# Constant-tile products on TensorE in the first stage, and new instruction orders on all engines

**Profiler page.** How to read it: one execution, slowest core, us unless ns; L and a number is a source line. 1 busy time by engine, 2 the same in 40 slices (tenths; PEclk the granted TensorE clock), 3 DMA queues, 4 the chain that set the end, 5 groups by cost and what they waited for, 6 DMA issues and landing times.

```text
span 336.7 us, 6761 instructions
## 1 busy us (share of the span) xinstructions
PE 320.5 (95%) x2412; PEld 279.8 (83%) x2412; DVE 241.9 (72%) x578; ACT 188.2 (56%) x493; POOL 105.6 (31%) x229
## 2 busy tenths in 40 slices
PE   4965999999999999999999999999999999999995
PEld 2734899988999998888887878887788789999995
DVE  2587965795697599578756687857777557777864
ACT  2457796343413435377766867448765804567640
POOL 1144311200202071687557474347434500100000
PEclk9967799999999999999999999999999999999999
DMA  6999960000000200015400000000000000010001
GB/s 190 276 309 275 360 229 0 3 0 2 1 2 0 58 23 2 0 44 126 109 13 1 2 1 2 2 0 3 0 3 0 3 0 2 0 34 16 18 23 39
DMA packets 14958, 18.27 MB, mean 54 GB/s; under 512 B 5836, under 2 KB 11405, under 8 KB 14798
## 3 DMA queue, kind: packets, MB, share of 16 engines
q1 hardware_dynamic: 14926, 17.85, 18.4%
HBM read 16.80 MB, written 1.05 MB: 53 GB/s over the span
## 4 chain that ended last, share of the span: by engine, by line
PE 88%; DVE 5%; POOL 2%; ACT 2%; issue 1%; DMA 1%; SPq 0%; POOLq 0%; ACTq 0%
PE bank L1443 31%; PE bank L1640 9%; PE bank L1659 9%; PE bank L1669 8%; PE bank L1627 8%; PE bank L1590 6%; PE bank L1722 3%; PE bank L1460 2%; PE bank L1550 2%; PE bank L1725 2%; PE bank L1709 2%; PE bank L1473 1%; PE bank L1527 1%; PE bank L1513 1%; PE bank L1467 1%
## 5 line engine op out<-in xcount | busy, mean ns | idle before, releaser
L430 POOL TENSOR_SCALAR P<-P,rowrcp 128x256 f32<-128x256 f32 x128 | 59.6, 485 | 60.6 <-DVE rowrcp L1072 60.3
L617 ACT ACTIVATE P<-bank,negmax 128x256 f32<-128x256 f32 x128 | 58.9, 481 | 16.5 <-DVE negmax L1076 8.2
L1076 DVE TENSOR_REDUCE negmax<-bank 128x4 f32<-128x1024 f32 x32 | 38.7, 1215 | 4.5 <-PE bank L1627 4.0
L1443 PE MATMUL bank<-XH,WH 128*128 128x256 f32 x128 | 38.6, 302 | 0.0
L1443 PE MATMUL bank<-XH,WL 128*128 128x256 f32 x128 | 36.5, 286 | 0.0
L1443 PE MATMUL bank<-XL,WH 128*128 128x256 f32 x128 | 36.5, 285 | 0.0
L1640 PE MATMUL bank<-ident,P 128*128 128x128 f32 x256 | 34.0, 276 | 0.0
L609 ACT ACTIVATE PT<-bank 128x512 f32<-128x512 f32 x32 | 19.4, 608 | 23.2 <-PE bank L1640 23.2
L1640 PEld LDWEIGHTS bank<-ident,P 128*128 128x128 f32 x256 | 28.4, 140 | 3.8 <-issue 1.5
L1659 PE MATMUL bank<-PT,KVN 128*64 128x256 f32 x256 | 31.2, 385 | 0.0
L1590 PE MATMUL bank<-wd,hb 128*128 128x256 f32 x128 | 28.7, 381 | 0.7 <-DVE hb L1010 0.7
(11 more groups left out here) (145 smaller groups left out, 780.1 us busy)
## 6 DMA issues: line engine op xcount, KB each, us to landing
stage<-in_wgu SPq DMA_DIRECT2D x4, 512.0 KB, 11.1
woT<-in_woT SPq DMA_DIRECT2D x4, 512.0 KB, 9.8
wq<-in_wq SPq DMA_DIRECT2D x4, 512.0 KB, 13.8
kcqT<-in_kcqT SPq DMA_DIRECT2D x4, 384.0 KB, 11.7
stageM<-in_gup SPq DMA_DIRECT2D x16, 96.0 KB, 2.5
X<-in_x SPq DMA_DIRECT2D x4, 256.0 KB, 6.1
wd<-in_wd SPq DMA_DIRECT2D x1, 1024.0 KB, 17.5
out_x<-X SPq DMA_DIRECT2D x8, 128.0 KB, 1.7
```

The lines of the kernel that those rows point to most:

```text
L430: last = pool.tensor_scalar(Pb[u % 2][:, h, :], Pb[u % 2][:, h, :], rowrcp[:, u % 4, h:h + 1], 1.0, ALU.mult, ALU.mult)
L617: last = act.activation(Pb[u % 2][:, h, :], bank[:, 2 * (u % 2) + h // 2, (h % 2) * S:(h % 2 + 1) * S], ACT.Exp, bias=negmax[:, u % 4, h:h ...
L1076: dve.tensor_reduce(negmax[:, u % 4, :], bank[:, 2 * (u % 2):2 * (u % 2) + 2, :].rearrange("p a (h s) -> p (a h) s", h=2), AX.X, ALU.max, ...
L1443: last = pe.matmul(dst, a, m, start=(n == 0), stop=(n == 3 * len(pairs) - 1))
```

**Timings so far.**

| | before |
|---|---|
| time, median of 3 runs | 337.84 us (337.67 to 338.39) |
| profiled execution, its own time | 338.52 us |
| its span | 336.7 us |
| TensorE (PE) busy | 320.5 us, 95% |
| VectorE (DVE) busy | 241.9 us, 72% |
| ScalarE (ACT) busy | 188.2 us, 56% |
| GpSimd (POOL) busy | 105.6 us, 31% |
| mean granted TensorE clock | 0.980 |

**Computes.**

```python
# layer 0, attention: kv = ctx @ W_k.T + b_k ; out = p @ kv ; sim = out @ kv.T / 16
#   attn = softmax(rownorm(sim) * gamma + beta)            (p = layernorm(x), result is 256x256)
x = x + _L0_xattn_ref(_layernorm(x, axis=-1), ctx_512, W_k, b_k, ln_gamma, ln_beta)
# layer 0, ffn: h = silu(x @ w_gate) * (x @ w_up), 2 of every 4 kept by magnitude, then @ w_down
x = x + _L0_ffn_ref(_layernorm(x, axis=-1), w_gate, w_up, w_down)
# layer 1, attention: 16 heads, queries through Wq, w_kc_q, W_qr; keys through rope and W_kr;
#   softmax; values through w_kc_kv and Wo
x = x + _L1_xattn_ref(_layernorm(x, axis=-1), ctx_512, Wq, w_kc_q, w_kc_kv, W_qr, W_kr, Wo)
# layer 1, mixture of experts: router softmax, top 8 of 32 merged into 8 groups, gate/up/down per group
x = x + _L1_ffn_ref(_layernorm(x, axis=-1), gate_weight, gate_up_proj, down_proj, merge_groups, dominant_experts)
```

**Modification.** A tile `spare` of 128x128 is set to ones by GpSimd at its start. A new TensorE function `keep_busy` multiplies it with itself, two products a call, into a part of PSUM bank 6 that nothing reads; 15 calls stand in the first stage, seven of them ahead of everything else. The lists of calls of SyncE (the order of the loads), GpSimd, ScalarE, VectorE and TensorE are laid out anew; the set of the other calls stays the same. The diff, with the order of TensorE to the start of the feed-forward and the order of the loads; the other lists are changed in like manner all along the kernel.

```diff
+        spare = sb("spare", [P, P])
...
+        dummy_set = sem("dummy_set")
...
             ident_load()
+            gain_load()
             w_load(0)
-            gain_load()
             x_load(2)
+            x_load(3)
+            index_load()
             qr_load(0)
             kcq_load(0)
-            x_load(3)
+            qr_load(1)
+            kr_load(0)
+            wq_load(0)
             wo_load(0)
+            wo_load(1)
+            kcq_load(1)
+            kr_load(1)
+            qr_load(2)
             w_load(1)
-            qr_load(1)
-            kcq_load(1)
-            wq_load(0)
-            index_load()
-            wo_load(1)
-            kr_load(0)
             w_load(2)
...
+            pool.memset(spare[:], 1.0).then_inc(dummy_set, 1)
             link(pool.memset(half[:], -0.5))
...
+            def keep_busy(n):
+
+                if n == 0:
+                    pe.wait_ge(dummy_set, 1)
+                for _ in range(2):
+                    pe.matmul(bank[:, 6, 0:P], spare[:, :], spare[:, :], start=True, stop=True)
...
+            keep_busy(0)
+            keep_busy(1)
+            keep_busy(2)
+            keep_busy(3)
+            keep_busy(4)
+            keep_busy(5)
+            keep_busy(6)
             kv_product(0)
+            kv_product(1)
+            ln_transpose(0)
             kvT_product(0)
-            ln_transpose(0)
-            kv_product(1)
-            kvT_product(1)
+            keep_busy(7)
+            keep_busy(8)
             out_product(0)
             ln_transpose(1)
+            keep_busy(9)
             sim_product(0)
+            keep_busy(10)
+            kvT_product(1)
+            out_product(1)
+            keep_busy(11)
             fold("G0")
-            out_product(1)
+            sim_product(1)
+            ln_transpose(2)
             fold("G1")
-            ln_transpose(2)
+            keep_busy(12)
+            fold("T0")
+            out_product(2)
+            keep_busy(13)
+            ln_transpose(3)
+            fold("M0")
             fold("N0")
-            sim_product(1)
-            fold("N1")
-            out_product(2)
-            ln_transpose(3)
-            ln_transpose(4)
             sim_product(2)
             out_product(3)
-            fold("T0")
+            keep_busy(14)
+            ln_transpose(4)
+            fold("T1")
+            fold("G2")
+            fold("N1")
+            fold("N2")
             gate(0, 0)
-            fold("M0")
-            fold("G2")
-            fold("T1")
             sim_product(3)
...
```

**Forecast.** TensorE, busy from 42 us on, was taken to bound the kernel, with its half-speed time before that to win. 1.7 + 2 + 1.8 - 1 + 0.5 = 5 us off gave 332.8 us, range 329.5 to 336.8 us.

**After the run.** Faster: a run takes 3.0% less time than it did.

| | before | after |
|---|---|---|
| time, median | 338.03 us (4 runs) | 327.92 us (4 runs, 327.67 to 328.12) |
| ratio | | 0.9699, 95% interval 0.9686 to 0.9713 |
| span of the profiled execution | 336.7 us | 326.1 us |
| TensorE busy | 320.5 us | 317.9 us, 10.7 us on `spare` included |
| mean granted TensorE clock | 0.980 | 0.995 |

A forecast was written before the change was run, and what follows sets the result against it.

The forecast's parts named there:

- the kvT_product leaves the chain, 1.7 us: In the first stage, the kvT_product just ahead of out_product moves behind it, taking 1.7 us off the chain.
- The dummies bring the opening products to full speed, hold the clock later, and cost 1 us: Head products at full speed by 5 us: 2 us; stretch from 32 to 37.2 us: 1.8 us; dummies' cost: 1 us.
- Neighbours of like shape, 0.5 us: In TensorE's list, a first product is some 0.1 us longer, perhaps ten fewer: 0.5 us off.
- New waits behind 42 us could turn it slower: After 42 us, new orders open waits for ScalarE or VectorE; two could give 340 us; slower had chance 0.09.
- The term for holding the clock later with dummies: From 32 to 37.2 us, 5.2 us at clock 0.50 become about 2.6 if idle time is broken up; 1.8 counted.
- the 1 us of cost for the eight calls: Eight dummy calls outside the idle time before 5 us cost up to 0.2 to 0.4 us each, 1 us in all.

**Why the prediction was wrong.**

The prediction was 332.8 us, 5 us off, with a range down to 329.5; measured were 327.92 us, 10.1 us off. The direction held, the size did not.

**The main cause of the outcome is the new orders, not the dummies.** With every dummy taken out and all orders new the kernel took 330.14 us, about 8 of the 10.1 us. With the 15 dummy calls put into the old orders it took 335.79 us, 2.5 us off. With the order of the tail (TensorE's calls behind the 100th, from the first attention units of layer 1 on) put back to the old one and all else changed it took 330.35 us, so the tail's order gives 2.4 us. The orders of the head alone (all that comes before it) took it to 334.12 us, a ratio of 0.9871 (0.9833 to 0.9909), so 3.1 to 5.6 us; its profiled execution had the 29th call done 2.2 us later than the kernel with the new tail, whose head has the same lists, at a granted clock of 0.50 and not 0.99 from 26.8 to 32 us. By the traces before, after and without dummies the parts are 6.2 us for the head's orders (the 100th TensorE call done at 130.26 and not at 136.43 us), 2.6 us for the tail's and 1.8 us for the dummies, which is all of the 10.6 us by which the spans differ.

**The step that failed first: "the kvT_product leaves the chain, 1.7 us" was right, but was counted as all that the head's orders give.** They gave 5.7 us by the end of TensorE's 29th call. In the kernel without dummies the first similarity statistics begin at 14.55 us, where they began at 16.57 us: 2.0 us. From there on the step failed, because the prediction read the first stage as TensorE time only:
- The residual update of batch 0 begins 6.87 us behind those statistics, not 8.85. That is another 2.0 us off the chain of VectorE, GpSimd and ScalarE ahead of LayerNorm 4, and it lies where ScalarE begins the exponentials: 5.56 us behind the statistics, not 7.54. No term of the sum had it. Behind the update 0.7 us are given back.
- The wait of 3.7 us for LayerNorm 4's rows is gone, without dummies too. `sim_product(2)`, `out_product(3)` and the fold steps T0 and M0, which stood behind it, stand ahead of it in the new list, and the rows of LayerNorm 4 are ready 3.3 us earlier (28.64, not 31.92 us). The prediction had put at 1.8 us what the *dummies* would do to that place and nothing for the wait itself.
- With the wait goes the stretch at a granted clock of 0.50 behind it. From 32 to 37.2 us the clock is 1.00 in the kernel without a dummy and was 0.50 before. This agrees with the page "TensorE: Matmul & The Clock Gate" of the Trainium skill, which says in Part 1 that activity releases the throttle and idle time brings it back.

By the traces, TensorE had done its first 29 calls at 42.50 us before, at 36.78 us in the new orders without dummies, and at 35.02 us with them: 5.7 us by order, 1.8 us by dummies.

**Which order it is could be settled only in part.** With the loads put back into the old sequence (all other orders new, no dummies) the kernel took 332.42 us, 2.3 us more by the medians, 1.7 us by the ratios to the kernel before and 1.3 to 1.5 us if only runs with a like clock record are compared. TensorE stood idle for 2.9 us ahead of fold T0, whose operand landed at 27.36 us and not at 16.71 us. For the rest no single move stands. In the kernel before, ScalarE's softmax of batch 0 moved ahead made 338.79 us; the same with VectorE's list fitted to it 338.86 us; the same move of the softmax with three TensorE steps laid ahead of the wait for LayerNorm 4 made 341.69 us, as a wait of 3.7 us came back in front of `out_product(3)`. In the first two VectorE waited 1.7 us for ScalarE's split of `out_product(1)`, which the softmax had pushed back; in the new lists that split stands ahead, and TensorE has the product done 3.3 us earlier (17.2, not 20.5 us). That the lists only pay together is what these runs suggest; a kernel with all of these moves and no others was not run, so which set of moves suffices stays open.

**"The dummies bring the opening products to full speed, hold the clock later, and cost 1 us": right in sum, by two misses that largely cancel.** The prediction had 2 + 1.8 - 1 = 2.8 us for them; they gave 2.5 us in the old orders and 2.2 us in the new. The six products of `out_product(0)` took 0.71 us on the chain and not 1.29. The seven opening calls alone, with the eight between the products taken out, gave 328.22 us, the same as all within the intervals and 1.9 us less than no dummies: the opening was worth the 2 us that it was counted for. The term for holding the clock later with dummies (1.8 us) measured about nothing in the new orders, where the wait of 3.7 us no longer exists, and the 1 us of cost for the eight calls measured about nothing too. That the sum came out near was luck. Seven calls were said to lie in idle time before 5 us; they ended at 6.39 us, 1.3 us behind the first real product of before.

**"Neighbours of like shape, 0.5 us": the mechanism was right and the size off by five.** Between the same two points of the attention of layer 1 the tile shape changes 64 times in the old list and 52 times in the new one, and that stretch went from 125.80 to 123.18 us, 2.6 us or 0.22 us a change. The prediction counted ten changes fewer at 0.1 us each, the longer first product alone, and then halved it. A change also costs at its other end: the last transpose ahead of one is followed 0.20 us later and not 0.11 us. TensorE was busy for 125.79 of the 125.80 us before and for all of the 123.18 us after, with 1086 instructions in both, so shorter waits have no part in it, and in the head the count of changes is 38 in both lists. A kernel in which only shapes were regrouped and no other call moved was not run.

**"New waits behind 42 us could turn it slower": didn't come.** In the changed kernel the one wait of TensorE behind 42 us is 0.9 us in the last part, and it was there before too.

**What to carry to other kernels.**

Where TensorE's list waits for a chain of other engines, ask what independent work the order could lay into the wait, and whether its operands are loaded by then, since such a wait was paid twice here: 3.7 us idle, and behind it 5.2 us at half clock. Count the changes of tile shape in the whole list and price each at both of its ends; here 12 fewer went with 2.6 us, as much as all the dummies gave. A call moved in one engine's list alone can leave a kernel as slow or slower (338.79 against 337.87 us here), because the other lists still have the old sequence, so judge a new set of orders as a set.

**What the runs showed of the hardware.**

The granted clock of a stretch can be recorded as 1.00 while products run at half pace. In the kernel with the new orders, the old order of the loads and no dummies the record says 1.00 from 20.7 to 26.8 us:

```profile
20.70:26.80 6.10, 3.13 (x16) 1.00 1.05 329
```

But in that stretch the products on `outS` begin 0.21 us apart, as at a granted clock of 0.50 elsewhere, and not 0.12 us:

```profile
21.82 0.41 PE L1503 MATMUL bank<-KTL,outS 128*128 128x256 f32 x1
22.03 0.41 PE L1503 MATMUL bank<-KTH,outS 128*128 128x256 f32 x1
22.24 0.41 PE L1503 MATMUL bank<-KTL,outS 128*128 128x256 f32 x1
```

The clock record of this trace begins at 30.56 us, with the rise to full clock; what stands ahead of it as 1.00 is not measured. It is so in the other traces too. In the kernel before the record begins at 16.75 us, and the products of `out_product(0)` ahead of that, from 13.11 us on, are 0.21 us apart; in the changed kernel it begins at 5.24 us, and the products on `spare` go from 0.21 to 0.11 us apart there.

So TensorE can stay at half pace for long while it is busy. In this execution it was busy for 11.38 of the 12 us from 5 to 17 us and still at half pace at 28.9 us. With the same TensorE list, no dummies and the new order of the loads the clock rose at 13.3 us. Why it rose so late here is not shown, and the mean clock of 0.999 of this run doesn't mean more than the 0.989 of the faster kernel with its own loads. The distance between like products is the safer reading.
